# A recurrent block and a mixture of experts: narrow matrix products laid on both halves of the array

## The edit

The product with B is turned round: B is the stationary side, and the two halves of a group's 512 tokens go to the array's left and right 64 columns, so that states come out as rows and the transposition falls away. The 1/rms of the tokens must then lie along the free axis: it is made in the first stage, transposed, stored to HBM, and loaded again, spread over 64 partitions for each half. The scan goes in two pieces of 256 tokens, with the carried state copied from one half of the partitions to the other. The product with C takes tokens 0 to 255 from the upper 64 rows and 256 to 511 from the lower 64. The FFN's last 48 hidden rows lie in rows 64 to 111 for one half of the tokens and 0 to 47 for the other. The gate's scores (32 columns) of a group's four tiles go to four column tiles, and one transposition takes the place of four. The core of the diff (sizes of tables, added constants, semaphores and the second copies of C, lambda and w2's last rows are left out):

```diff
...
     UP_AT = 64
+    GH = G // 2
     FIRST = HT // GT
...
     parts = nc.dram_tensor("parts", [T, D], F32).ap()
+    rinv_rows = nc.dram_tensor("rinv_rows", [NT, P], F32).ap()
...
-        cT = sb("cT", [N_STATE, D])
+        cT = sb("cT", [2 * N_STATE, D])
...
-        loglam = sb("loglam", [N_STATE, 1])
-        lam = sb("lam", [N_STATE, 1])
-        lam_b = sb("lam_b", [N_STATE, G])
+        loglam = sb("loglam", [2 * N_STATE, 1])
+        lam = sb("lam", [2 * N_STATE, 1])
+        lam_b = sb("lam_b", [2 * N_STATE, GH])
+        rinv_b = sb("rinv_b", [2 * N_STATE, 2, GH])
+        carried = sb("carried", [2 * N_STATE, 1])
...
         xT = take(DC * G).rearrange("p (c n) -> p c n", c=DC)
-        bu = take(GT * N_STATE).rearrange("p (t n) -> p t n", n=N_STATE)
-        hs = take(G)[0:N_STATE, :]
+        bu = take(GH)
+        hs = take(G)[:, 0:GH]
         x1 = take(GT * D).rearrange("p (t d) -> p t d", d=D)
...
         a0_xT = [take(DC * G).rearrange("p (c n) -> p c n", c=DC) for _ in range(2)]
-        a0_lT = [take(G)[0:E, :] for _ in range(2)]
+        a0_lT = [take(P) for _ in range(2)]
+        rinvT = take(2 * P)[0:HT, :].rearrange("p (h n) -> p h n", n=P)
         at[0] = 0
...
+        def state_rows(half):
+            return slice(half * N_STATE, (half + 1) * N_STATE)
+        def rest_rows(half):
+            return slice(UP_AT, UP_AT + REST) if half == 0 else slice(0, REST)
+        def half_cols(half):
+            return slice(half * GH, (half + 1) * GH)
...
+            def load_rinv(g):
+                for half in range(2):
+                    sp.dma_start(rinv_b[state_rows(half), g % 2, :],
+                                 rinv_rows[g * GT + 2 * half:g * GT + 2 * half + 2, :].rearrange("t p -> (t p)")
+                                 .partition_broadcast(N_STATE)).then_inc(rinv_loaded[g % 2], 16)
+            sp.wait_ge(rinv_stored[0], 16)
+            for g in range(2):
+                load_rinv(g)
...
                 store_part(g)
+                if g + 2 == FIRST:
+                    sp.wait_ge(rinv_stored[1], 16)
+                sp.wait_ge(bu_scaled, g + 1)
+                load_rinv(g + 2)
                 if g == 4:
...
                 load_x(g, g)
+            for g in range(FIRST + 1, FIRST + 3):
+                load_rinv(g)
             sp.wait_ge(part_kept, 16)
...
                         load_x(g + 5, g + 5)
+                    if t == 2 and g + 3 < GROUPS:
+                        sp.wait_ge(bu_scaled, g + 2)
+                        load_rinv(g + 3)
             for t in range(GT):
...
                 act.wait_ge(a0_products_ready, g + 1)
-                nc.scalar.activation(a0_lT[g % 2], ps[0:E, 4 + g % 2, :], ACT.Copy).then_inc(a0_lT_ready, 1)
+                nc.scalar.activation(a0_lT[g % 2], ps[:, 4 + g % 2, 0:P], ACT.Copy).then_inc(a0_lT_ready, 1)
+            def a0_rms(half):
+                of_half = slice(half * HT, (half + 1) * HT)
+                act.wait_ge(ms_x_ready, half + 1)
+                nc.scalar.activation(rinv[:, of_half], rinv[:, of_half], ACT.Sqrt, bias=rms_eps[:, :]
+                                     ).then_inc(rms_x_ready, 1)
+            def a0_keep_rinv(half):
+                act.wait_ge(a0_logits_ready, 8 * (half + 1))
+                nc.scalar.activation(rinvT[:, half, :], ps[0:HT, 7, 2 * P:3 * P], ACT.Copy).then_inc(rinvT_ready, 1)
+                act.wait_ge(rinvT_ready, half + 1)
+                act.dma_start(rinv_rows[half * HT:(half + 1) * HT, :], rinvT[:, half, :]
+                              ).then_inc(rinv_stored[half], 16)
             def a0_keep_logits(g):
+                if g % 8 == 7:
+                    a0_keep_rinv(g // 8)
                 act.wait_ge(a0_logits_ready, g + 1)
...
                     a0_keep_logits(g - 1)
-            act.wait_ge(ms_x_ready, 1)
-            nc.scalar.activation(rinv[:, :], rinv[:, :], ACT.Sqrt, bias=rms_eps[:, :]).then_inc(rms_x_ready, 1)
+                if (g + 2) % 8 == 7 and g > 0:
+                    a0_rms((g + 2) // 8)
             a0_keep_logits(GROUPS - 1)
...
             zT_copy(0)
+            for half in range(HALVES):
+                act.wait_ge(rinv_stored[half], 16)
             for g in range(FIRST):
...
+            def a0_mean_square(half):
+                of_half = slice(half * HT, (half + 1) * HT)
+                do(tt(rinv[:, of_half], mv[:, of_half, 1], rstd[:, of_half], ALU.mult))
+                tt(rinv[:, of_half], rinv[:, of_half], rstd[:, of_half], ALU.mult).then_inc(ms_x_ready, 1)
+            def a0_inverse(half):
+                of_half = slice(half * HT, (half + 1) * HT)
+                dve.wait_ge(rms_x_ready, half + 1)
+                do(nc.vector.reciprocal(rinv[:, of_half], rinv[:, of_half]))
+                dve.sem_inc(rinv_ready, 1)
...
                     a0_stats(g + 4)
+                if g + 2 in (7, 15):
+                    a0_mean_square((g + 2) // 8)
+                if g + 2 == 8:
+                    a0_inverse(0)
+            a0_inverse(1)
...
+                dve.wait_ge(rinv_loaded[n % 2], 32 * (n // 2 + 1))
                 dve.wait_ge(bu_ready, n + 1)
-                tt(bu, ps[:, 0, 0:GT * N_STATE].rearrange("p (t n) -> p t n", n=N_STATE),
-                   rinv[:, n * GT:(n + 1) * GT].unsqueeze(2).to_broadcast([P, GT, N_STATE]), ALU.mult
-                   ).then_inc(bu_scaled, 1)
+                tt(bu, ps[:, 0, 0:GH], rinv_b[:, n % 2, :], ALU.mult).then_inc(bu_scaled, 1)
             def scan(n):
-                dve.wait_ge(buT_ready, n + 1)
-                nc.vector.tensor_tensor_scan(hs, lam_b[:, :], ps[0:N_STATE, 1, :], 0.0, ALU.mult, ALU.add
-                                             ).then_inc(hs_ready, 1)
+                dve.wait_ge(bu_scaled, n + 1)
+                do(nc.vector.tensor_tensor_scan(hs[state_rows(0), :], lam_b[state_rows(0), :], bu[state_rows(0), :], 0.0,
+                                                ALU.mult, ALU.add))
+                nc.vector.tensor_copy(carried[state_rows(1), :], hs[state_rows(0), GH - 1:GH]).then_inc(carry_ready, 1)
+                dve.wait_ge(carry_ready, n + 1)
+                nc.vector.tensor_tensor_scan(hs[state_rows(1), :], lam_b[state_rows(1), :], bu[state_rows(1), :],
+                                             carried[state_rows(1), :], ALU.mult, ALU.add).then_inc(hs_ready, 1)
...
                     dve.wait_ge(down_done, c - HR + 1)
-                tt(h[c % HR][at_p, :], gate[s % 2][at_p, :], ps[at_p, up, :], ALU.mult).then_inc(h_made, 1)
+                if s < CH - 1:
+                    last = tt(h[c % HR], gate[s % 2], ps[:, up, :], ALU.mult)
+                else:
+                    for half in range(2):
+                        last = tt(h[c % HR][rest_rows(half), half_cols(half)], gate[s % 2][at_p, half_cols(half)],
+                                  ps[at_p, up, half_cols(half)], ALU.mult)
+                last.then_inc(h_made, 1)
...
-            do(tt(rinv[:, :], mv[:, :, 1], rstd[:, :], ALU.mult))
-            tt(rinv[:, :], rinv[:, :], rstd[:, :], ALU.mult).then_inc(ms_x_ready, 1)
...
             do(tt(skip_w[:, :], skip_w[:, :], ssmw_row, ALU.mult))
-            dve.wait_ge(rms_x_ready, 1)
-            do(nc.vector.reciprocal(rinv[:, :], rinv[:, :]))
             bu_scale(0)
...
                 for c in range(DC):
-                    last = mm(ps[0:E, 4 + g % 2, :], gT[:, c, :], a0_xT[g % 2][:, c, :], start=c == 0, stop=c == DC - 1)
+                    for t in range(GT):
+                        last = mm(ps[t * E:(t + 1) * E, 4 + g % 2, 0:P], gT[:, c, :], a0_xT[g % 2][:, c, t * P:(t + 1) * P],
+                                  start=c == 0, stop=c == DC - 1, tile_position=(0, t * E))
                 last.then_inc(a0_products_ready, 1)
...
                     pe.wait_ge(logits_kept, g - 1)
-                for t in range(GT):
-                    last = tp(ps[:, 6 + g % 2, t * E:(t + 1) * E], a0_lT[g % 2][:, t * P:(t + 1) * P], ident[0:E, 0:E])
+                last = tp(ps[:, 6 + g % 2, 0:P], a0_lT[g % 2], ident[:, :])
+                if g % 8 == 7:
+                    pe.wait_ge(rinv_ready, g // 8 + 1)
+                    last = tp(ps[0:HT, 7, 2 * P:3 * P], rinv[:, g // 8 * HT:(g // 8 + 1) * HT], ident[:, :])
                 last.then_inc(a0_logits_ready, 1)
...
                 pe.wait_ge(xT_ready, n + 1)
-                for t in range(GT):
-                    for c in range(DC):
-                        last = mm(ps[:, 0, t * N_STATE:(t + 1) * N_STATE], xT[:, c, t * P:(t + 1) * P],
-                                  bT[:, c, :], start=c == 0, stop=c == DC - 1)
+                for c in range(DC):
+                    for half in range(2):
+                        last = mm(ps[state_rows(half), 0, 0:GH], bT[:, c, :], xT[:, c, half_cols(half)],
+                                  start=c == 0, stop=c == DC - 1)
                 last.then_inc(bu_ready, 1)
-            def bu_transpose(n):
```

(33 more changed lines are left out.)

## The computation

```python
xn = _layernorm(x, axis=-1)
return x + _L0_attn_ref(xn, ...) + _L0_ffn_ref(xn, ...)

def _L0_attn_ref(x, ...):
    u = _rmsnorm(x, ssm_norm_w)
    lam = sigmoid(log_lambda)
    Bu = einsum('btd,nd->btn', u, B_w)          # 64 states
    h_t = lam * h_(t-1) + Bu_t                  # along the 512 tokens
    y = einsum('btn,dn->btd', hs, C_w) + D_skip * u
    x = x + y
    z = _rmsnorm(x, ffn_norm_w)
    gate = silu(einsum('btd,fd->btf', z, w1))   # D_FF = 688
    val = einsum('btd,fd->btf', z, w3)
    return x + einsum('btf,df->btd', gate * val, w2)

def _L0_ffn_ref(h, ...):                        # 32 experts of 128, 8 chosen
    scores = sigmoid(h @ gate_w.T)              # gate_bias decides the choice only
    ...                                         # top 4 of 8 groups, top 8 experts
    routed = sum over the chosen of tkw * ((silu(h @ w_gate) * (h @ w_up)) @ w_down)
    shared = (silu(h @ sh_gate.T) * (h @ sh_up.T)) @ sh_down.T
    return routed + shared
```

## The kernel as it stood

| what | value |
|---|---|
| time, median of 3 runs (lowest to highest) | 1774.15 us (1773.42 to 1776.26) |
| profiled execution: its time, its span | 1773.21 us, 1771.5 us |
| TensorE busy over the span | 1679.4 us (95%) |
| first stage, 4 to 66 us: PE, DVE, ACT busy | 53.93, 46.20, 46.85 of 62 us |
| 66 to 172.3 us: PE, DVE busy | 78.88, 82.18 of 106.3 us |
| 1500 to 1600 us (late groups): PE, DVE, ACT, POOL busy | 100.00, 57.82, 23.39, 77.14 of 100 us |
| chain of waits: the early groups' last part is stored from 518.61 us, for 9.91 us; first expert product | starts at 530.60 us |
| mean granted clock of TensorE, share of full | 0.972 |

### Its profile

One profiled execution on the slowest core, in us unless ns is written; L12 is line 12 of the kernel. 1 busy time (PEld: TensorE's weight loads), 2 busy tenths in 40 slices (PEclk: granted clock), 3 DMA queues, 4 the chain that ended last, 5 costly groups with the idle time before them and its releaser, 6 DMA issues.

```text
span 1771.5 us, 26639 instructions
## 1 busy us (share of the span) xinstructions
PE 1679.4 (95%) x8088; PEld 1233.4 (70%) x8088; DVE 990.6 (56%) x2815; ACT 629.7 (36%) x1301; POOL 1029.5 (58%) x1042
## 2 busy tenths in 40 slices
PE   7796899699979999999999999999999999999996
PEld 3453566366648888888999999888888666666663
DVE  7578554933334444444555677666666345566555
ACT  6521222022224444444444444444444222222220
POOL 0000777777777777776000477667665477777770
PEclk9897899899989999999999999999999999999998
DMA  5992333335678999999555799999998534433330
GB/s 167 323 326 70 132 121 127 130 128 219 229 277 275 296 295 296 292 300 290 178 177 176 230 294 291 292 293 292 291 291 278 187 114 125 122 112 111 110 109 31
DMA packets 259071, 371.87 MB, mean 210 GB/s; under 512 B 29186, under 2 KB 223602, under 8 KB 258676
## 3 DMA queue, kind: packets, MB, share of 16 engines
q1 hardware_dynamic: 209636, 227.47, 40.7%
q0 software_dynamic: 49152, 142.67, 24.2%
q10 hardware_dynamic: 144, 0.03, 0.0%
HBM read 185.80 MB, written 184.26 MB: 209 GB/s over the span
## 4 chain that ended last, share of the span: by engine, by line
PE 88%; DVE 8%; DMA 1%; issue 1%; ACT 1%; DVEq 0%; SPq 0%; ACTq 0%
PE ps L1394 28%; PE ps L1307 19%; PE ps L1408 13%; PE ps L1324 12%; PE ps L1382 7%; PE ps L1227 2%; PE ps L1260 2%; PE ps L1289 2%; PE ps L1299 1%; PE ps L1276 1%; PE ps L1220 1%; DMA parts<-arena 1%; DMA big<-in_x 1%; DVE big L1057 1%; PE ps L1283 0%
## 5 line engine op out<-in xcount | busy, mean ns | idle before, releaser
L563 POOL DMA_INDIRECT xe<-results,slots x384 | 386.8, 1007 | 335.0 <-DMA results<-arena 186.8
L1394 PE MATMUL ps<-arena 128*128 128x128 f32 (+1 forms) x2928 | 545.4, 334 | 11.4 <-DVE arena L1148 10.7
L1394 PEld LDWEIGHTS ps<-arena 128*128 128x128 f32 x2928 | 431.9, 191 | 100.3 <-ACT arena L682 61.2
L552 POOL DMA_INDIRECT sorted_rows<-big,slots x256 | 260.7, 1019 | 246.8 <-DVEq L911 169.1
L1148 DVE COPY arena<-big 128x512 f32 x366 | 154.4, 443 | 328.7 <-PE ps L1394 295.7
L552 POOL DMA_INDIRECT sorted_rows<-xe,slots x256 | 248.0, 969 | 78.0 <-issue 78.0
L1307 PE MATMUL ps<-arena,w 128*128 128x512 f32 x640 | 288.4, 593 | 0.0
L1408 PE MATMUL ps<-big,arena 128*128 x1088 | 280.0, 380 | 0.3 <-DVE arena L1156 0.3
L655 ACT ACTIVATE arena<-ps 128x512 f32<-128x512 f32 (+1 forms) x128 | 76.3, 596 | 567.5 <-PE ps L1307 523.5
L1037 DVE TENSOR_TENSOR arena<-arena,ps 128x512 f32<-128x512 f32 (+1 forms) x128 | 87.9, 688 | 314.2 <-ACT arena L655 313.1
L687 ACT ACTIVATE arena<-ps 128x256 f32<-128x256 f32 x272 | 104.4, 384 | 361.3 <-PE ps L1394 361.3
(11 more groups left out here) (206 smaller groups left out, 1381.3 us busy)
## 6 DMA issues: line engine op xcount, KB each, us to landing
arena<-sorted_rows SPq DMA_DIRECT2D x272, 288.0 KB, 3.7
results<-arena SPq DMA_DIRECT2D x272, 256.0 KB, 3.9
big<-in_x SPq DMA_DIRECT2D x32, 512.0 KB, 4.5
sorted_rows<-big SPq DMA_DIRECT2D x1, 13536.0 KB, 75.6
sorted_rows<-big SPq DMA_DIRECT2D x1, 9216.0 KB, 33.5
xe<-results,slots POOLq DMA_INDIRECT x384, 4.2
out<-xe SPq DMA_DIRECT2D x48, 128.0 KB, 4.2
big<-in_wexp SPq DMA_DIRECT2D x1, 5632.0 KB, 20.6
```

The lines of the kernel that those rows point to most:

```text
L552: pool.indirect_dma_start(out=sorted_rows[0:(FIRST_HALF if half == 0 else NTILE) * P, :], out_offset=bass.IndirectOffsetOnAxis(ap=slots[:, ...
L563: pool.indirect_dma_start(out=gathered_at[place(i)][:, k, :], out_offset=None, in_=results[0:(FIRST_HALF if half == 0 else NTILE) * P, :], ...
L1394: last = mm(ps[:, 2 + n % 2, (2 * u + s) * P:(2 * u + end) * P], wgu[n % 2][:, s, at_w:at_w + INNER], rT[n % 2][:, (2 * c + s) * P:(2 * c ...
```

## A guess before measuring

TensorE was taken to bound the late groups, with POOL's scatter a second path beside the early ones. Late groups saving 13 to 16 us and experts starting about 17 us earlier gave 1742 us, 1724 to 1766 in 8 of 10 cases.

## On the chip

Change in run time: -1.1%.

The changed kernel takes 1752.97 us (median; 1752.81 to 1754.16, 4 runs) against 1773.79 us before in the same comparison: ratio 0.9886, 95% interval 0.9873 to 0.9900, 20.8 us less. The profiled execution has a span of 1751.1 us against 1771.5.

What follows compares the result with a forecast made beforehand.

Steps and rivals of the forecast that it cites:

- The late groups: Late stage: 2.8 us of TensorE work saved a group, about 1 us returned as a wait; 13 to 16 us in all.
- five steps in place of eight: C's product and last rows: halves overlap, one product's two instructions do not; 0.7 us saved at each per group.
- the 16 at the upper end: Upper end of the late-stage gain, from seven groups at 1.8 us and the last rows of the eighth.
- The new wait: Before C's product: scan about 0.5 us longer, PE some 0.6 us earlier, so about 1 us a group is lost.
- The start: Stretch before the experts' first product: experts start about 17 us earlier.
- the scatter then starts about 8 us earlier: First stage: 6 us from the scores' product on four column tiles, and 2 more before routing is done.
- the 9 us: Supposed slack between the scatter's end and what could start then; PE's early groups gain enough to use it up.
- The way to the other side: Halves do not overlap, array split changes cost time at three places a group, scan wait all new: about 1779 us; slower 0.10.
- experts' part: Stretch after the experts' first product: nothing is changed in it.

## Looking back

### Why the prediction came out as it did

The time fell by 20.8 us where about 32 was forecast. The stage of the late groups came out as forecast; the start gave 5.2 us of the 17.

The main cause of the gain is that two products on opposite halves of the array run at the same time. C's product and the FFN's last 48 rows each went from 33.6 to 19.1 us with the same number of instructions of the same size; with both put on one half and all else left changed, they took 34.0 and 33.6 us again, the late stage 368.9 us in place of 356.9, and the kernel 1767.65 us in place of 1752.97. So these two products are 12.0 of the 15.0 us by which the late stage became shorter. The other 3.0 are what is left of B's turn, by sums from the chains of waits and not by a run of its own: with its transposition B took 1.73 + 0.44 us in a late group and takes 1.01 now, 1.16 us less, of which 0.14 go to the product behind it and, in six of seven groups, 0.59 to the new wait for the scan. The Trainium skill, TensorEngine Tiling (Array Packing), section Overview, gives up to 2x for a contraction of at most 64 rows; here the trace shows 33.6 / 19.1 = 1.76x for the two products of 64 and 48 rows.

- **The late groups, right.** I forecast 2.8 us of TensorE's work saved in a late group, about 1 us of it given back as a wait, and 13 to 16 us in all. TensorE's busy time in a group fell by 2.65 us, 0.59 us of idle time came up, and the stage became 15.0 us shorter (371.9 to 356.9). The sizes inside were off: I let the two instructions of one f32 product follow each other, five steps in place of eight, 1.2 us; C's product took 1.13 us in place of 1.92, so it and the last rows saved 0.8 and 0.9 us for 0.7 each. B saved 1.0 net for 1.4, because I took its 2.6 us from the mean of all 16 groups and in a late group it was 2.17. The wait was 0.59 us for 1. That the sum of the work came within 0.15 us is partly luck. My terms add up to 13.3 us; the 16 at the upper end was not derived.
- **The new wait, right.** I read from the old trace that C's product already started 0.27 us behind the scan, and forecast that a longer scan and an earlier TensorE would open a gap. The scan went from 1.20 to 1.64 us and the gap is there. With the scan put ahead of DVE's sum the gap is gone, a late group takes 43.75 us in place of 44.41, and the late stage 353.0 us.
- **The start, wrong in size: 17 us forecast, 5.2 measured.** Two steps failed. First, "the scatter then starts about 8 us earlier" counted only what the change takes away. The product for the scores fell even further than I said, from 32.2 to 10.7 us where I took half, and the first product with B was done at 65.3 us, about 7.4 us earlier than before. But the new form needs 1/rms along the free axis, by a store and a load, and SP issued that load behind four x loads; DVE waited 5.6 us for it, and the scatter started at 169.3 us in place of 172.3. With these loads put ahead, DVE scaled at 66.00 us, the scatter started at 166.4 us, and the kernel took 1748.58 us. I had the new loads in the diff and gave them no term in the sum.
- Second, "PE's early groups gain more than that and use up the 9 us or so that lie between the scatter's end and what could start then": the early groups did end early, at about 496.5 us in place of 518.5, but the store of their last part hung on the scatter as before. The 9 us were misread: I took 509.8 us, where the scatter's last instruction starts, for its end, but SP waited for its rows until 515.4 and then came to the store at about 518.5, just as the part was made. In SP's order the store stands behind the wait for the scatter, four row loads, a weight load and one more store, so in the kernel after it went out at 513.97 us, again some 3 us behind the first row load, and the experts waited for it until it had landed. The 5.2 us are thus in the main the scatter's landing: behind it SP went on at 510.95 us in place of 515.44. Of these 4.5 us its earlier last instruction gives 1.4, and why the rest of the landing was faster no run shows. With the store put first, the experts started 10.7 us behind the scatter's landing in place of 14.5, and then the last piece of weights, queued behind the same wait and 6.66 us under way, set the start. So the store alone was worth 3.8 us more.
- **The way to the other side did not come.** A loss by changing the array's split at three places in a group was to end at 1779 us. Products of full width right behind a split one do take 1.92 us in place of 1.73, 0.2 us each, far below what is saved. But behind C's product it was so before the change too, when C stood on one half alone (the second row below, against another product of the same kind); only the one behind B is new, 1.92 us in place of 1.78.

```profile
1456.90 1.73 PE ps L1324 x8
1463.99 1.92 PE ps L1324 x8
```

The Trainium skill, TensorEngine Tiling (Array Packing), section Tiling Modes, says that changing the tiling mode drains the engine. The 0.2 us would fit, and no run here isolates it.

The sum in one line: late stage -15.0 (forecast -13 to -16), start -5.2 (forecast -17; 3.5 to 5.2 by the other runs with the same start), experts' part -0.2 (forecast 0).

### What to carry to other kernels

Where a product fills half of the array's rows, try the other half for a second one. In this kernel two such products ran at once; the trace shows it as a fall of total busy time (33.6 to 19.1 us) at a nearly unchanged mean of one instruction (405 and 419 ns). What the new layout needs (here 1/rms along another axis, by way of HBM) gets its own term in the forecast, down to its place in the queue that loads it: here its loads cost DVE 5.6 us. When an engine's work ends earlier, read what stands between its result and those who wait for it: here SP's order kept a part that was ready at 496.5 us until 513.97, behind a wait that had nothing to do with it.

### What the hardware showed that was not expected

- The overlap is nearly complete (in a late group the last rows went from 1.92 to 1.06 us and C's product from 1.92 to 1.13, where half would be 0.96), and the order in which the products are written doesn't matter: with the tiles taken as 0, 2, 1, 3 or as 0, 1, 2, 3, a late group took 44.41 and 44.42 us. The start of C's product, in steps of 0.2 us (TensorE's busy time with its instructions in brackets, then the weight loads), shows two at a time in the kernel after (first) against one in the kernel before:

```profile
1497.80:1498.00 0.20, 0.11 (x2) 0.11 (x3) 1.00 0.50 184
1498.00:1498.20 0.20, 0.20 (x2) 0.19 (x4) 1.00 0.23 82
```

```profile
1461.90:1462.10 0.20, 0.10 (x1) 0.11 (x1) 1.00 1.13 308
1462.10:1462.30 0.20, 0.20 (x1) 0.19 (x2) 1.00 0.76 266
```

- The Trainium skill, TensorE: Matmul & The Clock Gate, Part 3 (Packing small matmuls), says that products start and end strictly in program order. With two products of one half written first, products one after another on that half would hold back those on the other by that rule, and the group would be longer. It was not (44.42 us against 44.41), and two instructions ran from the start of C's product there too. Where in the tool chain or the engine the order changes, no run here shows.
- Four column tiles of 32 columns gave 32.2 / 10.7 = 3.0x for the scores' product, and the first stage hardly gained from it: with the old product put back, DVE scaled B's first product at 70.37 us in place of 69.97, as the loads of 1/rms set that time.
